# A graph network on eight cores: transfers merged and reordered, more warm-up matmuls, new step orders on all engines

### Which function is being tuned?

```python
h = jnp.maximum(_layernorm(x, axis=-1), 0.0)            # x: 64 graphs x 128 nodes x 256
x = x + gnn0(h, adj, W1, b1, W2, b2, W3, b3)            # relu(adj@(h@W1)+b1), relu(adj@(.@W2)+b2), adj@(.@W3)+b3
h = jnp.maximum(_layernorm(x, axis=-1), 0.0)
qk = h @ Wqk; q, k = jnp.split(qk, 2, axis=-1); v = h @ Wv
agg = jnp.einsum('bij,bjd->bid', adj, k * mask[:, :, None])
w = mask / sqrt(256) * jnp.einsum('bid,bid->bi', q, agg)
x = x + jax.nn.softmax(w, axis=1)[:, :, None] * v
```

### What does the change do?

- The adjacency of pair 0 and the small columns (mask, b1, b2) arrive in one transfer, "first", into one tile; adj:0 and columns:0 are gone as transfers of their own.
- The order of the loads is new: x:0 and x:1 come first, then "first", w1, adj:1, w2, and so on; the two q and k transfers move from places 2 and 4 of 15 to places 11 and 12 of 14, ahead of b3 and wv.
- Thirteen warm-up matmuls in place of six. The products m:0 and m:1 move from ahead of zT:0 to behind o2:1 and o2:2.
- The step that added epsilon to the variance (tile ve) is gone: the statistics tile has three more elements, which hold a count of zero, a mean of zero and a sum of squares of EPS * F, and the aggregation takes them in. They are set by two memsets for each pair at the start of VectorE's list.
- The probabilities are normalised as rows on VectorE (p_row) and then transposed, instead of by a matmul with a diagonal matrix of the inverse sums.
- w1's low part is made on VectorE instead of GpSimd. The first o1, s2 and s3 wait for the low part of the weight only before the passes that read it.
- The order lists of all engines are new.

```diff
@@ -35,30 +35,30 @@
 
 STORE_ORDER = (0, 1, 2)
 SP_ORDER = """
-x:0 qk:0 x:1 qk:1 weight:w1 adj:0 x:2 columns:0 adj:1 weight:w2 x:3 b3:0 weight:wv adj:2 weight:w3 adj:3
+x:0 x:1 first:0 weight:w1 adj:1 weight:w2 x:2 adj:2 weight:w3 x:3 adj:3 qk:0 qk:1 b3:0 weight:wv
 """
 PE_ORDER = """
-warm:6 m:0/0 m:1 zT:0/1 zT:1/2 o1:0/3 o1:1/4 zT:2/5 s2:0/6 s2:1/7 o2:0/1 o1:2/2 o2:1/3 zT:3/4 s3:0/6 s2:2/5 x1:0/7
-o1:3/0 o2:2/1 s3:1/2 s2:3/4 x1:1/6 s3:2/3 h2T:0/5 o2:3/7 x1:2/0 t:0/1 s3:3/2 h2T:1/4 agg:0/6 v:0/3 x1:3/5 v:1/7
-agg:1/0 h2T:2/2 t:1/6 t:2/4 h2T:3/5 agg:2/1 turn_w:0/0 agg:3/2 t:3/6 turn_p:0/1 v:2/0 turn_w:1/5 v:3/2 v:4/4
-turn_p:1/6 v:5/1 v:6/3 v:7/7
+warm:13 zT:0/0 zT:1/1 o1:0/2 o1:1/3 s2:0/4 s2:1/5 o2:0/6 zT:2/7 o2:1/0 m:0/1 o1:2/2 zT:3/3 s3:0/4 s2:2/5 s3:1/6 x1:0/7
+o1:3/2 o2:2/0 m:1 x1:1/4 s2:3/3 s3:2/5 h2T:0/7 o2:3/6 x1:2/2 t:0/0 s3:3/1 h2T:1/4 agg:0/3 x1:3/5 agg:1/7 v:0/6 h2T:2/2
+t:1/1 t:2/4 h2T:3/5 turn_w:0/3 agg:2/0 v:1/7 agg:3/2 turn_p:0/1 t:3/3 v:2/0 v:3/5 turn_w:1/1 v:4/2 v:5/4 turn_p:1/6
+v:6/7 v:7/3
 """
 ACT_ORDER = """
-h:0 h:1 zT_hi:0 zT_hi:1 h:2 o1:0 o1:1 zT_hi:2 s2:0 m_hi:0 s2:1 o2:0 h:3 o1:2 zT_hi:3 s3_hi:0 o2:1 s2:2 o1:3 o2:2
-s3_hi:1 h2:0 s2:3 h2m_hi:0 s3_hi:2 h2T_hi:0 o2:3 h2:1 h2m_hi:1 s3_hi:3 h2T_hi:1 agg:0 h2:2 h2m_hi:2 h2T_hi:2 agg:1
-h2:3 h2m_hi:3 h2T_hi:3 agg:2 exp:0 agg:3 p_col:0 scale_v:0 exp:1 p_col:1
+h:0 h:1 zT_hi:0 zT_hi:1 o1:0 o1:1 s2:0 h:2 s2:1 zT_hi:2 o2:0 h:3 o1:2 o2:1 s3_hi:0 zT_hi:3 s3_hi:1 s2:2 o1:3 o2:2
+m_hi:0 h2:0 h2m_hi:0 s2:3 s3_hi:2 h2T_hi:0 o2:3 h2:1 h2m_hi:1 s3_hi:3 h2T_hi:1 h2:2 agg:0 h2m_hi:2 h2T_hi:2 agg:1 h2:3
+h2m_hi:3 exp:0 h2T_hi:3 agg:2 p_col:0 agg:3 scale_v:0 exp:1 p_col:1
 """
 DVE_ORDER = """
-stats1:0 aggr1:0 stats1:1 aggr1:1 shift1:0 w_hi:w1 shift1:1 stats1:2 aggr1:2 w_hi:w2 zT_lo:0 shift1:2 stats1:3
-zT_lo:1 aggr1:3 o1_hi:0 aT_hi:0 o1_lo:0 o1_hi:1 o1_lo:1 w_hi:w3 shift1:3 w_hi:wv zT_lo:2 aT_hi:1 m_lo:0 aT_hi:2
-o2_hi:0 o1_hi:2 o1_lo:2 zT_lo:3 s3_lo:0 o2_hi:1 x1:0 stats2:0 aggr2:0 aT_hi:3 o1_hi:3 o1_lo:3 o2_hi:2 shift2:0
-s3_lo:1 x1:1 stats2:1 aggr2:1 s3_lo:2 h2T_lo:0 shift2:1 o2_hi:3 x1:2 h2m_lo:0 stats2:2 h2m_lo:1 aggr2:2 s3_lo:3
-h2T_lo:1 shift2:2 x1:3 stats2:3 aggr2:3 weigh:0 shift2:3 h2T_lo:2 weigh:1 h2m_lo:2 h2m_lo:3 least:0 h2T_lo:3 weigh:2
-inverse:0 weigh:3 least:1 inverse:1 out:1 out:2 out:3
+stats1:0 aggr1:0 stats1:1 shift1:0 aggr1:1 aT_hi:0 shift1:1 w_hi:w1 w_lo:w1 zT_lo:0 w_hi:w2 zT_lo:1 stats1:2 aT_hi:1
+o1_hi:0 o1_lo:0 aggr1:2 o1_hi:1 o1_lo:1 shift1:2 stats1:3 w_hi:w3 aT_hi:2 aggr1:3 shift1:3 zT_lo:2 w_hi:wv o2_hi:0
+o1_hi:2 o2_hi:1 o1_lo:2 s3_lo:0 zT_lo:3 x1:0 stats2:0 s3_lo:1 aT_hi:3 o1_hi:3 aggr2:0 o1_lo:3 o2_hi:2 shift2:0 m_lo:0
+x1:1 stats2:1 aggr2:1 h2m_lo:0 s3_lo:2 shift2:1 h2T_lo:0 o2_hi:3 x1:2 stats2:2 h2m_lo:1 aggr2:2 s3_lo:3 shift2:2
+h2T_lo:1 x1:3 stats2:3 aggr2:3 weigh:0 shift2:3 h2T_lo:2 weigh:1 h2m_lo:2 least:0 h2m_lo:3 p_row:0 h2T_lo:3 weigh:2
+weigh:3 least:1 p_row:1 out:1 out:2 out:3
 """
 POOL_ORDER = """
-pow1:0 pow1:1 w_lo:w1 pow1:2 w_lo:w2 add_b3:0 aT_lo:0 pow1:3 aT_lo:1 w_lo:w3 o2_lo:0 add_b3:1 o2_lo:1 aT_lo:2
-add_b3:2 pow2:0 o2_lo:2 minus_mask:0 w_lo:wv pow2:1 o2_lo:3 aT_lo:3 add_b3:3 pow2:2 pow2:3 add_v:0
+pow1:0 pow1:1 w_lo:w2 pow1:2 pow1:3 w_lo:w3 aT_lo:0 o2_lo:0 minus_mask:0 add_b3:0 o2_lo:1 add_b3:1 w_lo:wv aT_lo:1
+aT_lo:2 pow2:0 o2_lo:2 add_b3:2 pow2:1 add_b3:3 aT_lo:3 o2_lo:3 pow2:2 pow2:3 add_v:0
 """
 
 
...
@@ -104,7 +104,8 @@
         ident = sb("ident", [P, P])
         minus_half = sb("minus_half", [P, GB])
         zeros = sb("zeros", [P, 512], BF16)
-        columns = sb("columns", [P, B + 2 * C])
+        first = sb("first", [P, GB * P + B + 2 * C])
+        columns = first[:, GB * P:]
         mask_col = columns[:, 0:B]
         b1_col = columns[:, B:B + C]
         b2_col = columns[:, B + C:B + 2 * C]
@@ -117,12 +118,11 @@
 
 
         x_pair = per_pair("x_pair", [P, GB, F])
-        aT = per_pair("aT", [P, GB, P])
+        aT = [first[:, 0:GB * P].rearrange("p (g n) -> p g n", g=GB)] + [sb(f"aT{p}", [P, GB, P]) for p in range(1, PAIRS)]
         aT_hi = per_pair("aT_hi", [P, GB, P], F32R)
         aT_lo = per_pair("aT_lo", [P, GB, P], F32R)
-        stats = per_pair("stats", [P, GB, 6])
+        stats = per_pair("stats", [P, GB, 9])
         mv = per_pair("mv", [P, GB, 2])
-        ve = per_pair("ve", [P, GB])
         rstd = per_pair("rstd", [P, GB])
         shift = per_pair("shift", [P, GB])
         h = per_pair("h", [P, GB, F])
@@ -141,7 +141,7 @@
         e_row = [sb(f"e_row{q}", [n, P]) for q, n in enumerate(rows)]
         e_sum = [sb(f"e_sum{q}", [n, 1]) for q, n in enumerate(rows)]
         e_inv = [sb(f"e_inv{q}", [n, 1]) for q, n in enumerate(rows)]
-        e_diag = [sb(f"e_diag{q}", [n, n]) for q, n in enumerate(rows)]
+        p_row = [sb(f"p_row{q}", [n, P]) for q, n in enumerate(rows)]
         p_col = [sb(f"p_col{q}", [P, n]) for q, n in enumerate(rows)]
 
         place = {p: (q, GB * i) for q, pairs in enumerate(SOFTMAX) for i, p in enumerate(pairs)}
@@ -170,7 +170,6 @@
         adj_loaded = sems("adj_loaded", range(PAIRS))
         qk_loaded = sems("qk_loaded", range(C))
         weight_loaded = sems("weight_loaded", WEIGHTS)
-        columns_loaded = sem("columns_loaded")
         b3_loaded = sem("b3_loaded")
 
         ident_zeroed = sem("ident_zeroed")
@@ -182,8 +181,9 @@
         weight_lo_made = sems("weight_lo_made", WEIGHTS + ("m",))
 
 
-        stats_made, mv_made, ve_made, rstd_made, shift_made = (
-            sems(n, (1, 2)) for n in ("stats_made", "mv_made", "ve_made", "rstd_made", "shift_made"))
+        eps_made = sem("eps_made")
+        stats_made, mv_made, rstd_made, shift_made = (
+            sems(n, (1, 2)) for n in ("stats_made", "mv_made", "rstd_made", "shift_made"))
         h_made, h2_made = sem("h_made"), sem("h2_made")
         b3_added = sem("b3_added")
         aT_hi_made, aT_lo_made = sem("aT_hi_made"), sem("aT_lo_made")
...
@@ -211,8 +211,11 @@
             def load_x(p):
                 sp.dma_start(x_pair[p][:], x[p]).then_inc(x_loaded[p], 16)
 
+            def load_first(_):
+                sp.dma_start(first[:], first_in).then_inc(adj_loaded[0], 16)
+
             def load_adj(p):
-                sp.dma_start(aT[p][:], adjT[p]).then_inc(adj_loaded[p], 16)
+                sp.dma_start(aT[p][:], adjT[p - 1]).then_inc(adj_loaded[p], 16)
 
             def load_qk(d):
                 sp.dma_start(qk[:, d], qkT[d]).then_inc(qk_loaded[d], 16)
@@ -220,13 +223,10 @@
             def load_weight(name):
                 sp.dma_start(raw[name][:], weights[name]).then_inc(weight_loaded[name], 16)
 
-            def load_columns(_):
-                sp.dma_start(columns[:], cols).then_inc(columns_loaded, 16)
-
             def load_b3(_):
                 sp.dma_start(b3_all[:], b3.partition_broadcast(P)).then_inc(b3_loaded, 16)
 
-            load = {"x": load_x, "adj": load_adj, "qk": load_qk, "weight": load_weight, "columns": load_columns, "b3": load_b3}
+            load = {"x": load_x, "first": load_first, "adj": load_adj, "qk": load_qk, "weight": load_weight, "b3": load_b3}
             for what, at in steps_of(SP_ORDER):
                 load[what](at)
 
@@ -257,7 +257,7 @@
 
             def negate_mask(_):
 
-                pool.wait_ge(columns_loaded, 16)
+                pool.wait_ge(adj_loaded[0], 16)
                 pool.tensor_scalar(minus_mask[:], mask_col, -SCALE, None, ALU.mult).then_inc(minus_mask_made, 1)
 
             def weight_low(name):
@@ -266,8 +266,8 @@
 
             def power(layer, p):
 
-                pool.wait_ge(ve_made[layer], p + 1)
-                pool.tensor_tensor(rstd[p][:], ve[p][:], minus_half[:], ALU.pow).then_inc(rstd_made[layer], 1)
+                pool.wait_ge(mv_made[layer], p + 1)
+                pool.tensor_tensor(rstd[p][:], mv[p][:, :, 1], minus_half[:], ALU.pow).then_inc(rstd_made[layer], 1)
 
             def add_b3(p):
 
@@ -314,7 +314,7 @@
 
             def o1_whole(p):
                 if p == 0:
-                    act.wait_ge(columns_loaded, 16)
+                    act.wait_ge(adj_loaded[0], 16)
                 act.wait_ge(o1_done, p + 1)
                 for c in range(C):
                     last = nc.scalar.activation(feat[p][:, c], by_chunk("o1", p)[:, c], ACT.Relu, bias=b1_col[:, c:c + 1])
@@ -378,10 +378,18 @@
         @block.vector
         def _(dve):
             nc.vector.memset(zeros[:], 0.0).then_inc(zeros_made, 1)
+            for p in range(PAIRS):
+                nc.vector.memset(stats[p][:, :, 6:8], 0.0)
+                last = nc.vector.memset(stats[p][:, :, 8:9], EPS * F)
+            last.then_inc(eps_made, 1)
 
             def weight_high(name):
                 dve.wait_ge(weight_loaded[name], 16)
                 nc.vector.tensor_copy(hi[name][:], raw[name][:]).then_inc(weight_hi_made[name], 1)
+
+            def weight_low(name):
+                dve.wait_ge(weight_hi_made[name], 1)
```

(59 more changed lines are left out.)

### What does the profiler show before the change?

How to read it: one execution, slowest core, us unless ns; L and a number is a source line. 1 busy time by engine, 2 the same in 40 slices (tenths; PEclk the granted TensorE clock), 3 DMA queues, 4 the chain that set the end, 5 groups by cost and what they waited for, 6 DMA issues and landing times.

```text
span 62.2 us, 1110 instructions; the slowest of 8 cores (60.4 to 62.2 us)
## 1 busy us (share of the span) xinstructions
PE 53.5 (86%) x388; PEld 49.1 (79%) x388; DVE 45.2 (73%) x122; ACT 33.4 (54%) x70; POOL 27.1 (44%) x33
## 2 busy tenths in 40 slices
PE   2957039999889999999999999999689999999930
PEld 0304037999789999998998999999589999898910
DVE  1043703708989996799899598899999999858650
ACT  5200075133785779548095778967249989282000
POOL 4004045435919267960995885299221200035000
PEclk9999955558999999999999999999999999999999
DMA  0499699974100000000000000000000000000863
GB/s 0 165 279 83 217 297 285 285 287 171 42 0 0 0 0 0 11 0 0 5 0 0 0 11 5 0 0 0 0 0 0 0 0 0 0 11 0 324 246 105
DMA packets 3029, 4.40 MB, mean 71 GB/s; under 512 B 464, under 2 KB 1360, under 8 KB 3024
## 3 DMA queue, kind: packets, MB, share of 16 engines
q1 hardware_dynamic: 3024, 4.33, 24.4%
HBM read 3.28 MB, written 1.05 MB: 70 GB/s over the span
## 4 chain that ended last, share of the span: by engine, by line
PE 57%; DMA 15%; DVE 14%; SPq 6%; issue 2%; ACT 1%
PE psum L522 45%; DMA w_raw<-in_w 15%; PE psum L591 6%; DVE node_lo L448 5%; PE psum L553 3%; DVE stats L396 2%; PE psum L619 2%; SPq L212 2%; DVE feat_lo L420 2%; SPq L215 1%; SPq L218 1%; ACT feat L330 1%; DVE shift L411 1%; PE psum L663 1%; DVE x_pair L442 1%
## 5 line engine op out<-in xcount | busy, mean ns | idle before, releaser
L304 ACT ACTIVATE h<-x_pair,shift,rstd 128x256 f32<-128x256 f32 x16 | 8.7, 594 | 10.5 <-DVE shift L411 10.5
L270 POOL TENSOR_TENSOR rstd<-ve,minus_half 128x2 f32<-128x2 f32 x8 | 5.8, 725 | 10.6 <-DVE ve L406 10.5
L396 DVE BATCH_NORM_STATS2 stats<-x_pair 128x6 f32<-128x256 f32 x16 | 6.0, 416 | 5.1 <-DMA x_pair<-in_x 5.0
L522 PE MATMUL psum<-w_hi,feat_hi 128*128 128x256 f32 x32 | 8.3, 293 | 0.0
L522 PE MATMUL psum<-w_lo,feat_hi 128*128 128x256 f32 x32 | 8.0, 282 | 0.0
L286 POOL TENSOR_TENSOR feat_lo<-feat,feat_hi 128x512 fp32r<-128x512 f32 x4 | 5.2, 1290 | 4.8 <-DVE feat_hi L432 4.8
L542 PE MATMUL psum<-qk 128*128 128x256 f32 x8 | 3.2, 540 | 3.7 <-DMA qk<-in_qkT 3.7
L522 PEld LDWEIGHTS psum<-w_hi,feat_hi 128*128 128x128 f32 x32 | 6.1, 190 | 0.2 <-DVE feat_hi L424 0.2
L522 PEld LDWEIGHTS psum<-w_lo,feat_hi 128*128 128x128 f32 x32 | 6.1, 191 | 0.0
L542 PEld LDWEIGHTS psum<-qk 128*128 128x128 f32 x8 | 1.9, 257 | 5.3 <-DMA qk<-in_qkT 5.0
L553 PEld LDWEIGHTS psum<-aT,h 128*128 128x128 f32 x32 | 5.6, 262 | 0.2
(11 more groups left out here) (75 smaller groups left out, 149.6 us busy)
## 6 DMA issues: line engine op xcount, KB each, us to landing
x_pair<-in_x SPq DMA_DIRECT2D x4, 256.0 KB, 6.1
w_raw<-in_w SPq DMA_DIRECT2D x3, 256.0 KB, 8.4
out<-x_pair SPq DMA_DIRECT2D x3, 256.0 KB, 2.0
qk<-in_qkT SPq DMA_DIRECT2D x2, 256.0 KB, 5.2
aT<-in_adjT SPq DMA_DIRECT2D x4, 128.0 KB, 7.7
wv_raw<-in_wv SPq DMA_DIRECT2D x1, 256.0 KB, 8.9
out<-x_pair SPq DMA_DIRECT2D x2, 128.0 KB, 1.7
b_all<-in_b SPq DMA_DIRECT2D x1, 128.0 KB, 9.2
```

The costliest lines, as they stand in the source:

```text
L270: pool.tensor_tensor(rstd[p][:], ve[p][:], minus_half[:], ALU.pow).then_inc(rstd_made[layer], 1)
L304: nc.scalar.activation(dst[p][:, g], x_pair[p][:, g], ACT.Relu, bias=shift[p][:, g:g + 1], scale=rstd[p][:, g:g + 1]).then_inc(made, 1)
L396: last = nc.vector.bn_stats(stats[p][:, g, :], x_pair[p][:, g, :])
L522: last = nc.tensor.matmul(o, left_lo if w == "left" else left_hi, right_lo if w == "right" else right_hi, start=first and n == 1, stop=fin ...
```

### How long did it take before?

| | us |
|---|---|
| time, median of 2 runs (63.94 to 65.33) | 64.63 |
| the profiled execution's own time | 63.98 |
| its span on the slowest core (core 4; all cores 60.4 to 62.2) | 62.2 |
| PE busy, share of the span | 53.5, 86% |
| DVE busy | 45.2, 73% |
| ACT busy | 33.4, 54% |
| POOL busy | 27.1, 44% |

### Faster or slower?

Run time went down by 5.4%.

| | before | changed |
|---|---|---|
| time, median of the runs compared side by side | 64.69 us | 60.94 us (60.64 to 61.27) |
| the profiled execution's own time | 63.98 us | 60.75 us |
| span of its slowest core | 62.2 us (core 4) | 59.0 us (core 0) |
| spans of all cores | 60.4 to 62.2 us | 57.9 to 59.0 us |
| PE busy, share of the span | 53.5, 86% | 52.8, 90% |

The changed kernel takes 0.9457 of the time before, with an interval of 0.9417 to 0.9497: 3.75 us less in the medians, faster by more than 2%. Some executions of every kernel here are slower, with a lower clock on part of the cores, and the ratios leave them out, so a ratio can differ from the quotient of two medians. The forecast time was 61.8 us.

The account below looks back on a forecast made before the run. The prediction took TensorE as the bound from its first o1 on, after a poor start. It summed -4.5 + 2.0 + 0.6 - 0.3 to about -2.2 us on 63.98 us: 61.8 us, 8 in 10 between 60.3 and 63.6.

Parts of the forecast that it names:

- TensorE bounds the kernel from its first o1 on: Dense work from the first o1 product at 13.93 us: TensorE is the bound, with VectorE close behind.
- Busy all the time: From 20 us on in the profile before: TensorE was said to be busy without a break.
- The first o1 near 9.4 us instead of 13.93: Start of the kernel: earlier h, thirteen warm-ups and faster zT were to bring o1:0 forward, 4.5 us gained.
- the shift of pair 0: Early steps: pulled ahead of work that waited for x:1, helping the first h start at 6.2 us instead of 7.82.
- The m products cost 2.0 us in the dense stretch: m:0 and m:1, moved into the dense stretch, each cost about half of 2.08 us, 2.0 us together given back.
- Small waits of 0.6 us while w2, x:2 and w3 arrive: Waits for these three transfers were to give back another 0.6 us of the gain.
- 0.3 us back from VectorE: A lighter VectorE was to bring 0.3 us or more back.
- nothing from the softmax change: The softmax change, like the store at the end, was put at about nothing.
- The 2.2 us: Forecast net gain over the whole kernel, -4.5 + 2.0 + 0.6 - 0.3, taken from the profiled execution's 63.98 us.
- The forecast's strongest rival: VectorE can't follow, early gaps lower the clock, m still costs 2 us or more: 65.2 us; slower given 0.04.

Follow-up runs that it names:

- the rebuilt kernel: The kernel before with load order, thirteen warm-ups, late m, list heads in order of arrival and shift1:1 ahead of w1's cast; 61.33 us, ratio 0.9579.

### Why was the prediction right, and where a step of it was off?

**Main cause.** The kernel is faster because TensorE begins its dense work 4.15 us earlier on the mean core (first o1 at 9.21 us instead of 13.36), while the stretch behind it grew by only 1.36 us on the mean core, although the two displaced m products (0.87 us each, 1.74 together) now stand in it. That makes 2.79 us on the mean core (61.24 to 58.45). Ahead of the first o1, no m product stands in the way any more, and the sixteen matmuls of the first two zT take 2.3 us on every core instead of 2.8 to 3.9, since the longer warm-up leaves TensorE at full speed. The time is that of the slowest core, and the slowest core lies closer to the mean now: 0.6 us above it on the average of its executions, 1.0 us on the average of those executions of the kernel before beside the experiments that the ratios count. That is some 0.4 us of the other 0.96; the rest is open. That the poor start makes this spread fits the clock readings (at least two cores with a mean granted clock of 0.972 or less in each of these executions before, none under 0.991 after), but no run shows it by itself.

The early start needs three things at once: q and k late in the queue, so that x:1 comes early; enough warm-ups; and step lists whose heads follow the order of arrival. Taken away from the changed kernel, the first, the second, and one step of the third each cost a good part of the gain, and in the kernel before the first two without the third gave nothing:

| kernel | first o1, mean core | mean span | time, median |
|---|---|---|---|
| before | 13.36 | 61.24 | 64.69 |
| changed | 9.21 | 58.45 | 60.94 |
| changed, q and k early in the queue | 12.22 | 62.03 | 64.36 |
| changed, six warm-ups in place of thirteen | 9.69 | 59.69 | 62.32 |
| changed, statistics of pair 2 ahead of the first low part in VectorE's list | 9.06 | 59.81 | 62.22 |
| before, with load order, warm-ups and late m | 9.72 | 61.74 | 63.95 |
| the same, and the heads of the step lists in order of arrival | 9.36 | 58.79 | 61.33 |

The last of these is 3.1 us under the 64.43 us of the kernel before beside it. It still has the late orders and the small steps (epsilon, softmax) of the kernel before, and the adjacency of pair 0 and the columns in two transfers: merging them is not needed for most of the gain.

**TensorE bounds the kernel from its first o1 on: right.** It is busy 10.00 of 10 us from 20 to 30 us both before and after. "Busy all the time" from 20 us on was a little too much: it lost 0.78 us from 40 to 50 us before and 0.76 us from 30 to 40 us after. With the statistics of pair 2 ahead of the first low part, TensorE waited 1.36 us on the mean core in its first o1, and the mean span grew by 1.36 us: lost early time was not won back later.

**The first o1 near 9.4 us instead of 13.93: right in size.** It starts at 9.90 us on the slowest core after, 4.03 us earlier than on the slowest core before; 4.5 us were forecast. h started at 6.41 us (6.2 forecast), the warm-ups ended at 6.5 us (7 forecast), and TensorE waited 0.63 us for h and 0.70 us for adj:1. The two zT took 1.13 and 1.16 us where they had taken 3.62 us together. One reason given was not so: the shift of pair 0 was said to move ahead of the work that waits for x:1. It moved ahead of the aggregation of pair 1 only; the statistics of pair 1, which wait for x:1, still stand ahead of it. The first h came early because x:1 did: with q and k early in the queue VectorE waited 2.93 us for x:1, and the first h started at 8.47 us.

**The m products cost 2.0 us in the dense stretch: nearly right.** In the chain of waits of the changed kernel the first takes 0.87 us, so the two cost about 1.74 us.

**Small waits of 0.6 us while w2, x:2 and w3 arrive, 0.3 us back from VectorE, nothing from the softmax change: off.** From the first o1 to the last matmul the slowest core took 45.66 us before and 46.28 us after, 0.62 us more. With 1.74 us of m in it the rest of the stretch became 1.12 us shorter, where the forecast had it 0.3 us longer. TensorE lost only 0.11 us from 10 to 15 us and nothing from 15 to 20 us. Three parts of the 1.12 us can be read. The kernel before ran its first matmuls from 13.9 to 15.2 us at a granted clock of 0.83, about 0.2 us. TensorE stood 1.16 us in the whole stretch before and 0.88 us after, 0.28 us less. And its two products with the diagonal took about 0.3 us more than the two transposes. The other 0.3 us or so are open. The slowest core before was a slow one in this stretch, too: on the mean core the stretch without m became only 0.38 us shorter (1.36 less 1.74). The small steps, put at nothing or left out of the sum, count in it: with the epsilon step and the matmul with the diagonal put back, the changed kernel took 0.7 us more behind its first o1 on the mean core, about 0.3 us for the two products and 0.25 us in a longer wait of TensorE, 1.0 us in place of 0.7 or 0.8, for an operand whose chain holds the epsilon step.

**The sum was taken from a base that was too low.** The 2.2 us were subtracted from the profiled execution's 63.98 us, which was one of the fastest runs of the kernel before; its median was 64.63 us. From the median the same terms give 62.4 us. So the forecast of 61.8 us came nearer to 60.94 us than its terms deserved, and that part is luck: profile against profile the gain was 3.2 us (63.98 to 60.75), not 2.2.

**What the argument did not see.** It credited the load order, the warm-ups and the shift of pair 0, and named the other new orders only as a lighter VectorE. With load order, warm-ups and late m alone, the kernel before took 63.95 us, no faster than 63.69 us of the kernel before beside it, although its first o1 started at 9.72 us on the mean. VectorE's old list had the statistics of pair 2 ahead of the first low part and waited 2.79 us for x:2, and TensorE stood 2.07 us in the middle of o1 on that core. On the eight cores it waited 1.3 to 2.3 us for low parts and up to 2.7 us for h. The clock fell on two of the cores alone (0.79 and 0.87 in two stretches of 5 us on one); the others kept 1.00 and were as slow, so the waits and not the clock took the gain. The earlier the first products run, the more a step that waits for a later transfer must stand behind them. The heads of all the lists together were worth more than that one step: putting them in order of arrival took the mean span from 61.74 to 58.79 us, while moving the one step back in the changed kernel cost 1.36 us.

The forecast's strongest rival was that VectorE, 9.86 of 10 us busy late, could not follow, that early gaps let the clock fall, and that it ends at 65.2 us, a figure given without a sum. VectorE could follow: with the late orders left as they were it was 9.80 of 10 us busy from 40 to 50 us, TensorE lost 0.77 us there as ever, and the gain of 3.1 us stood. Early gaps did take away the gain where the lists did not fit the load order, mainly by the waits themselves.

**What stays open.** The remaining orders, the early work on w1's low part and the small steps together are worth the difference between 61.33 us and 60.94 (or 60.50) us. The small steps alone cost about 0.7 us behind the first o1 when they were put back into the changed kernel, but the rebuilt kernel, which has them too, is only 0.2 us longer there (49.43 us against 49.24). So some of what it keeps from the kernel before must be as good as or better than the new; which part, no run shows. The late place of m was not moved by itself either.

### What carries over to other kernels?

When every engine runs a fixed list, a new load order is only worth what the lists let through: behind each transfer that now comes later, look in every engine's list for steps that wait for it and stand ahead of work already ready. Fill the time before the first real product with matmuls until that product can start, since a gap can cost the clock of the work behind it: six warm-ups in place of thirteen made this kernel 1.4 us slower. Add up a forecast from the median of the runs, not from the profiled run, and check per core when the dense work starts.

### What did the runs show of the hardware?

**Matmuls at half speed under a granted clock of 1.00.** With six warm-ups, core 2 ran its two zT in 2.05 and 1.91 us, and four o1 matmuls in 1.20 us, against 1.13, 1.16 and 0.72 us in the changed kernel. Yet the clock in its windows from 8 to 12 us reads 1.00. Core 0 of the same run reads 0.50 from 8 to 10 us. The Trainium skill, "TensorE: Matmul & The Clock Gate", section "Seeing it yourself", warns of this: such clock events in a trace have been seen to be unreliable. The rows here agree with it, so durations are the surer sign.

The kernel before shows it too: on core 5, whose clock reads 1.00 from 10 to 15 us, a zT matmul took 421 ns, against 275 ns in the changed kernel.

**A gap early on can cost twice.** A gap of 2.8 us after six warm-ups, with the first work behind it no later than with thirteen, made the kernel 1.4 us slower. With q and k early in the queue a gap of 3.16 us also delayed the work; the clock read 0.50 from 10 to 15 us, and the kernel took at least 2.75 us more. The waits of 0.63 and 0.70 us in the changed kernel were followed by matmuls of full speed, as was one of 1.85 us on its core 1. A gap of 2.07 us in the kernel before with the new start alone was followed by a fall of the clock, and most of the other cores, which waited about as long in all but in shorter pieces (core 0: 1.14 and 0.76 us for low parts), kept 1.00.
